# A four-layer graph network on one core: preparation with direct loads, two passes in one block, one scaling on ACT

**Trace summary.** One profiled execution on the slowest core, in us unless ns is written; L12 is line 12 of the kernel. 1 busy time (PEld: TensorE's weight loads), 2 busy tenths in 40 slices (PEclk: granted clock), 3 DMA queues, 4 the chain that ended last, 5 costly groups with the idle time before them and its releaser, 6 DMA issues. The chain is left out here.

```text
span 2803.9 us, 35960 instructions
## 1 busy us (share of the span) xinstructions
PE 1926.8 (69%) x8621; PEld 1175.0 (42%) x8621; DVE 2179.0 (78%) x4431; ACT 1139.3 (41%) x2999; POOL 2011.4 (72%) x1778
## 2 busy tenths in 40 slices
PE   2687886999999688888884777777774445666200
PEld 1566664444444223222232767677674222332100
DVE  2899896788887699999995888888885999787300
ACT  0445453555555566666661343333332112222100
POOL 0777773777776666667655888888886777788787
PEclk9988787999999799999996555555555555555555
DMA  5344443222221211111111333333333763122222
GB/s 178 108 127 126 127 126 89 57 58 61 66 64 43 48 38 42 43 43 48 44 40 32 44 48 44 49 44 49 45 47 73 235 229 112 19 8 12 14 15 15
DMA packets 186567, 189.91 MB, mean 68 GB/s; under 512 B 115137, under 2 KB 125641, under 8 KB 186205
## 3 DMA queue, kind: packets, MB, share of 16 engines
q1 hardware_dynamic: 86137, 136.78, 15.7%
q0 software_dynamic: 100352, 52.39, 15.6%
HBM read 115.05 MB, written 83.20 MB: 71 GB/s over the span
## 5 line engine op out<-in xcount | busy, mean ns | idle before, releaser
L1327 DVE SCALAR_TENSOR_TENSOR l_z<-l_types,relcol,bank 128x2048 f32<-128x2048 f32 x196 | 454.1, 2338 | 15.6 <-PE bank L1451 13.8
L1428 PE MATMUL bank<-l_z,l_wrel 128*64 128x512 f32 x1568 | 382.1, 609 | 94.2 <-DVE l_z L1327 91.2
L1725 PE MATMUL bank<-l_v,l_equal 128*128 128x65 f32 x1568 | 346.0, 419 | 50.2 <-DVE l_equal L1591 26.4
L1563 POOL DMA_INDIRECT sum_table<-l_sums,l_add_ring x196 | 310.3, 1583 | 83.4 <-issue 58.2
L1725 PEld LDWEIGHTS bank<-l_v,l_equal 128*128 128x128 f32 x1568 | 338.2, 332 | 67.9 <-issue 67.9
L676 POOL DMA_INDIRECT out_dram<-slots,last_idx x196 | 306.0, 1561 | 66.4 <-issue 64.6
L671 POOL DMA_INDIRECT slots<-in_x_dram,src_idx x196 | 207.9, 1061 | 168.1 <-issue 127.9
L676 POOL DMA_INDIRECT x_table<-slots,last_idx x196 | 194.9, 994 | 137.8 <-DVE slots L1358 86.0
L676 POOL DMA_INDIRECT x_table<-l_x,last_idx x196 | 202.6, 1034 | 82.4 <-issue 54.4
L671 POOL DMA_INDIRECT slots<-sum_table,src_back x196 | 207.4, 1058 | 65.7 <-issue 53.6
L671 POOL DMA_INDIRECT slots<-x_table,src_back x196 | 200.3, 1022 | 59.6 <-issue 56.2
(11 more groups left out here) (275 smaller groups left out, 4554.0 us busy)
## 6 DMA issues: line engine op xcount, KB each, us to landing
x_table<-res SPq DMA_DIRECT2D x96, 256.0 KB
sum_table<-l_zeros SPq DMA_DIRECT2D x49, 292.5 KB
l_types<-type_row SPq DMA_DIRECT2D x49, 256.0 KB, 3.4
l_key_row<-src_row SPq DMA_DIRECT2D x49, 256.0 KB, 3.9
l_node_sums<-sum_table SPq DMA_DIRECT2D x16, 780.0 KB, 6.1
rows<-in_x_dram SPq DMA_DIRECT2D x48, 256.0 KB
l_outs<-x_table SPq DMA_DIRECT2D x16, 768.0 KB, 8.1
out_dram<-l_outs SPq DMA_DIRECT2D x16, 768.0 KB, 4.0
```

Of the source, the lines that this page charges most:

```text
L1327: vec.scalar_tensor_tensor(out=z[:, n % 2], in0=types[:, g.buf], scalar=k.relcol[:, n * WIDE:n * WIDE + 1], in1=k.bank[g.buf][:, :].unsque ...
L1428: pe.matmul(k.bank[3 + g.buf][at:at + D, :], wrel[:, n, :], z[:, n // WIDE % 2, n % WIDE, :], start=n < 2, stop=n >= PAIRS - 2).then_inc(z ...
L1563: pool.indirect_dma_start(k.sum_table[:, :], bass.IndirectOffsetOnAxis(ap=add_ring[:, g.buf, t:t + 1], axis=0), sums[:, g.buf, t, :], None ...
L1725: mm = pe.matmul(k.bank[5 * g.buf][:, t * (D + 1):(t + 1) * (D + 1)], equal[:, u, t * P:(t + 1) * P], v[:, u, :], start=u == 0, stop=u == ...
```

**Timings so far.**

| what | us |
|---|---|
| median of 3 runs (2796.8 to 2802.58) | 2799.59 |
| profiled execution, its own time | 2806.77 |
| its span | 2803.9 |
| first row load of the dense pass issued | 70.43 |
| last DVE instruction of the dense pass starts | 472.07 |
| PE busy from 240 to 440, of 200 | 163.37 |
| DVE busy in that stretch | 186.01 |
| ACT busy in that stretch | 100.29 |
| POOL busy in that stretch | 150.57 |
| granted TensorE clock in that stretch, share of full | 0.85 |

**Reference program.**

```python
h = jnp.maximum(_layernorm(x, axis=-1), 0.0)
# layer 0: per edge, then summed by target node, then per node
msg_in = jnp.concatenate([h[src], h[dst], edge_attr_32], axis=1)
messages = jax.nn.relu(msg_in @ w_m1 + b_m1) @ w_m2 + b_m2
aggregated = jax.ops.segment_sum(messages, dst, num_segments=NODES)
u = jax.nn.relu(jnp.concatenate([h, aggregated], axis=1) @ w_u1 + b_u1)
x = x + h + u @ w_u2 + b_u2
h = jnp.maximum(_layernorm(x, axis=-1), 0.0)
# layer 1: x + per-relation messages / in_degree + h @ self_weight + bias
# layer 2: attention over edges;  layer 3: mean of messages, relu, layernorm
```

**Change tried.**

1. In `prepare` the index arrays are loaded straight from the inputs into on-chip tiles, with shifts of -1, 0 and 1, and the padding is written by memsets. The copies to the padded tables, except that of the edge attributes, move into the branch for unsorted edges, as do the second loads. The matmul of the sortedness test stands ahead of the eight relation matmuls, the bias splitting on DVE after the array casts. The broadcast load of `same` and the copy of the attributes are awaited in layer 0 rather than at the end of `prepare`.
2. `dense` and `layer0` return their steps, and one block runs them. The first four or five rounds of the edges are put behind the last rounds of the nodes. Layer 0 reuses on-chip buffers of the dense pass, and some of its PSUM banks are exchanged.
3. In the dense pass the first scaling with its ReLU goes from one DVE instruction of 128x512 to eight ACT instructions of 128x64, and the add that reads its result moves to the next round.
4. `EARLY`, the edge groups gathered during the dense pass, goes from 36 to 40.

```diff
-EARLY = 36
+EARLY = 40

-def rounds(eng, groups, skew, step, alone=0):
+def rounds(eng, groups, skew, step, alone=0, begun=0, then=None):
     first = max((skew + 3) // 2, (alone + 1) // 2) * 2
     last = groups // 2 * 2
-    for r in range(first):
+    for r in range(begun, first):
         step(Group(0, r))
     with eng.Fori(first // 2, last // 2) as pair:
         step(Group(pair, 0))
         step(Group(pair, 1))
     for r in range(last, groups + skew):
         step(Group(0, r))
+        if then is not None and r >= groups:
+            then(Group(0, r - groups))

 # prepare, sync
-                sp.dma_start(k.dst_s[1:1 + EDGES, 0].rearrange("(a b) -> a b", a=200),
-                             k.dst.rearrange("(a b) -> a b", a=200)).then_inc(copied, 16)
...
-                sp.wait_ge(copied, 9 * 16)
-                sp.dma_start(cur_i[:, :, :], square(k.dst_s, 1)).then_inc(order_in, 16)
-                sp.dma_start(prev_i[:, :, :], square(k.dst_s, 0)).then_inc(order_in, 16)
+                sp.wait_ge(pads, 7)
+                for to, shift, loaded in ((cur_i, 0, order_in), (prev_i, -1, order_in), (next_i, 1, arrays_in)):
+                    load_square(sp, to, k.dst, shift, loaded)
+                load_square(sp, src_i, k.src, 0, arrays_in)
+                load_square(sp, typ_i, k.etype, 0, arrays_in)
...
-                sp.wait_ge(same_in, 16)

+        def load_square(sp, to, edges, shift, loaded):
+            lead = max(0, -shift)
+            if lead:
+                sp.dma_start(to[0:1, 0, lead:], edges[0:P - lead].unsqueeze(0)).then_inc(loaded, 16)
+            sp.dma_start(to[lead:ROWS, 0, :], edges[lead * P + shift:ROWS * P + shift].rearrange("(q f) -> q f", f=P)).then_inc(loaded, 16)
+            sp.dma_start(to[0:FULL, 1, :], edges[ROWS * P + shift:(ROWS + FULL) * P + shift].rearrange("(q f) -> q f", f=P)
+                         ).then_inc(loaded, 16)
+            sp.dma_start(to[FULL:FULL + 1, 1, 0:REST - shift], edges[EDGES - REST + shift:EDGES].unsqueeze(0)).then_inc(loaded, 16)

 # prepare, tensor
             def _(pe):
+                pe.wait_ge(order_v, 5)
+                pe.matmul(k.bank[4][0:1, 0:1], falls_sum[:, :], ones_col[0:ROWS, :],
+                          start=True, stop=True).then_inc(falls_added, 1)
                 pe.wait_ge(coeff_in, 32)
...
-                pe.wait_ge(order_v, 5)
-                pe.matmul(k.bank[4][0:1, 0:1], falls_sum[:, :], ones_col[0:ROWS, :],
-                          start=True, stop=True).then_inc(falls_added, 1)

 # dense, vector
                     if first:
-                        vec.wait_ge(rooted0, g0.n + 1)
-                        vec.reciprocal(inverse[:, 0, :], roots[:, 0, :]).then_inc(inverted0, 1)
-                        vec.wait_ge(inverted0, g0.n + 1)
-                        scale_rows(vec, ln0, cen0[:, g0.buf], inverse[:, 0, :], cen0[:, g0.buf])
+                vec.wait_ge(rooted0, g0.n + 1)
+                if g0.from_second():
+                    vec.wait_ge(scaled0, ((g0 - 2).n + 1) * NG)
+                vec.reciprocal(inverse0[:, g0.buf, :], roots[:, 0, :]).then_inc(inverted0, 1)
...
-                        vec.tensor_tensor(res0[:, g0.buf], rows[:, g0.buf], cen0[:, g0.buf], ALU.add).then_inc(ln0, 1)
+            g = r - 1
+            if g.within(DG):
+                vec.wait_ge(scaled0, (g.n + 1) * NG)
+                vec.tensor_tensor(res0[:, g.buf], rows[:, g.buf], cen0[:, g.buf], ALU.add).then_inc(added0, 1)

 # dense, scalar, at the end of a round
+            g = r
+            if g.within(DG):
+                act.wait_ge(inverted0, g.n + 1)
+                for j in range(NG):
+                    act.activation(cen0[:, g.buf, j, :], cen0[:, g.buf, j, :], ACT.Relu,
+                                   scale=inverse0[:, g.buf, j:j + 1]).then_inc(scaled0, 1)

 # dense, tensor
-                        pe.wait_ge(ln0, g.n * 5 + 4)
+                pe.wait_ge(scaled0, (g.n + 1) * NG)

 # one block
+def dense_and_layer0(nc, k, nodes, edges):
+    with nc.Block(no_gpsimd_drain=True) as block:
+        @block.sync
+        def _(sp):
+            begin = edges.sync(sp)
+            rounds(sp, DG, 5, nodes.sync(sp), then=begin)
+            rounds(sp, EG, 0, begin, alone=6, begun=5)
...
+        @block.gpsimd
+        def _(pool):
+            unrolled(EARLY, 0, nodes.gpsimd(pool))
+            unrolled(EG, 3, edges.gpsimd(pool))
...
+        @block.vector
+        def _(vec):
+            vec.memset(edges.zeros[:, :, :], 0.0).then_inc(edges.zeroed, 1)
+            begin = edges.vector(vec)
+            rounds(vec, DG, 4, nodes.vector(vec), then=begin)
+            rounds(vec, EG, 5, begin, begun=4)
```

More of the change, by code:

```diff
@@ L229, in build @@
         k.x_gathered = pair_of_sems("x_gathered")
+        k.same_in, k.attr_copied = sem("same_in"), sem("attr_copied")
         prepare(nc, k)
-        dense(nc, k)
-        layer0(nc, k)
+        with ExitStack() as passes:
+            of_nodes = dense(nc, k, passes)
+            of_edges = layer0(nc, k, passes, of_nodes)
+            dense_and_layer0(nc, k, of_nodes, of_edges)
         layer1(nc, k)
@@ L330, in prepare @@
         ranked_out = sem("ranked_out")
-        back = sem("back")
+        back, reloaded = sem("back"), sem("reloaded")
         STEPS = SLOTS // COUNT_CHUNK * 2 + 7
         wide = k.slots[:, 0:SLOTS]
+        FULL = EDGES // P - ROWS
+        REST = EDGES % P
+        def load_square(sp, to, edges, shift, loaded):
[6 more added lines that the diff above has]
+            sp.dma_start(to[FULL:FULL + 1, 1, 0:REST - shift], edges[EDGES - REST + shift:EDGES].unsqueeze(0)).then_inc(loaded, 16)
         def square(a, first=0):
@@ L377, in _ @@
                     sp.dma_start(to, frm).then_inc(weights_in, 16)
+                sp.dma_start(k.attr_s[0:EDGES, :].rearrange("(a b) d -> a (b d)", a=200),
+                             k.attr.rearrange("(a b) d -> a (b d)", a=200)).then_inc(k.attr_copied, 16)
+                sp.dma_start(k.attr_s[EDGES:SLOTS, :], zero_attr[:, :]).then_inc(k.attr_copied, 16)
+                sp.wait_ge(filled, 6)
                 sp.wait_ge(flag_ready, 1)
@@ L382, in _ @@
                 with sp.If(unsorted > 0):
+                    sp.dma_start(k.dst_s[1:1 + EDGES, 0].rearrange("(a b) -> a b", a=200),
+                                 k.dst.rearrange("(a b) -> a b", a=200)).then_inc(copied, 16)
+                    sp.dma_start(k.dst_s[0:1, :].rearrange("a b -> b a"), dst_pad[:, 0:1]).then_inc(copied, 16)
+                    sp.dma_start(k.dst_s[1 + EDGES:SLOTS + 2, :].rearrange("a b -> b a"),
+                                 dst_pad[:, 1:PAD + 2]).then_inc(copied, 16)
+                    sp.dma_start(k.src_s[0:EDGES, 0].rearrange("(a b) -> a b", a=200),
+                                 k.src.rearrange("(a b) -> a b", a=200)).then_inc(copied, 16)
+                    sp.dma_start(k.typ_s[0:EDGES, 0].rearrange("(a b) -> a b", a=200),
+                                 k.etype.rearrange("(a b) -> a b", a=200)).then_inc(copied, 16)
+                    sp.dma_start(k.src_s[EDGES:SLOTS, :].rearrange("a b -> b a"), src_pad[:, :]).then_inc(copied, 16)
+                    sp.dma_start(k.typ_s[EDGES:SLOTS, :].rearrange("a b -> b a"), zero_pad[:, :]).then_inc(copied, 16)
+                    sp.wait_ge(copied, 7 * 16)
+                    sp.wait_ge(k.attr_copied, 32)
+                    sp.wait_ge(arrays_in, 9 * 16)
                     sp.dma_start(wide.bitcast(I32), k.dst_s[1:1 + SLOTS, 0].partition_broadcast(P)).then_inc(wide_in, 16)
@@ L404, in _ @@
                     sp.wait_ge(back, 64)
[L407 to L411, removed]
+                    sp.dma_start(cur_i[:, :, :], square(k.dst_s, 1)).then_inc(reloaded, 16)
+                    sp.dma_start(prev_i[:, :, :], square(k.dst_s, 0)).then_inc(reloaded, 16)
+                    sp.dma_start(next_i[:, :, :], square(k.dst_s, 2)).then_inc(reloaded, 16)
+                    sp.dma_start(src_i[:, :, :], square(k.src_s)).then_inc(reloaded, 16)
+                    sp.dma_start(typ_i[:, :, :], square(k.typ_s)).then_inc(reloaded, 16)
                 sp.wait_ge(arrays_v, 6)
@@ L511, in _ @@
             def _(vec):
+                for a, value in ((cur_i, NODES), (prev_i, NODES), (next_i, NODES), (src_i, NODES), (typ_i, 0)):
+                    vec.memset(a[96:ROWS, 1, :], value).then_inc(filled, 1)
+                vec.wait_ge(filled, 5)
+                vec.memset(prev_i[0:1, 0, 0:1], -1).then_inc(pads, 1)
+                vec.memset(next_i[96:ROWS, 1, P - 1:P], -1).then_inc(pads, 1)
                 vec.memset(zero_attr[:, :], 0.0).then_inc(pads, 1)
@@ L528, in _ @@
                 vec.tensor_scalar(k.relcol[D:P, :], k.relcol[D:P, :], 1.0, None, ALU.add).then_inc(idx_ready, 1)
[L530 to L541, removed]
+                vec.wait_ge(order_in, 7 * 16)
                 vec.tensor_copy(cur[:, :, :], cur_i[:, :, :]).then_inc(order_v, 1)
@@ L600, in _ @@
```

(247 more changed lines are left out.)

769 lines of the change are left out of this document (290 added, 479 removed).

**After the run.** Slower: a run takes 2.7% more time than it did.

The changed kernel takes 2875.23 us (median of 4 runs, 2874.57 to 2875.9), the kernel before 2799.74 us in the same comparison: a ratio of 1.027, 95% interval 1.0257 to 1.0283. It is slower by 75.5 us. The profiled execution has a span of 2872.4 us, against 2803.9. That of the kernel before was a long one: it took 2806.77 us, 7 above the median. So the differences between the two traces add up to 68.5 us, 7 less than the medians differ, and a stretch is known to a few us only.

The account below looks back on a forecast made before the run. The changed part was taken as a string of three stages, savings reaching the end whole unless POOL or the granted clock takes them back: 2799.6 - 19 (preparation) - 20 (boundary) + 1 = 2761 us, range 2737 to 2783.

Parts of the forecast that it names:

- Dense pass: Dense pass rounds: DVE frees only about 0.16 us of a 7.29 us dependence loop; 0 to +3 us in all.
- ACT's scaling: Dense pass, ACT: eight instructions take 1.96 us in 2.33 us idle, ending some 0.3 us later; the two nearly cancel.
- Preparation: Before the dense pass: 16 direct load issues of about 0.4 us, relation matmuls near 15 us, index transposes near 29; -19 us.
- Boundary between the dense pass and layer 0: Dense pass to layer 0: 7 us for the barrier and 13 for overlapping draining and filling rounds; -20 us.
- POOL: Dense pass, POOL: 32 more gathers, 40 us, about its idle time before layer 0; 0 to 2 us.
- The sum: Whole kernel: 2799.6 - 19 - 20 + 1 = 2761 us.
- The way to the other side: Dense pass: ACT's instructions take 2.7 us, longer loop adds 39 us, overlap gives nothing; 2813 us; chance of slower 0.03.

**Why the prediction was wrong.**

The main cause of the slowdown is the two-buffer row tile of the dense pass, held one round longer. The scaling moved to ACT, where it ends late in the round, so the add that reads both the scaled rows and the raw rows moved to the next round, and the load of group r may start only after the add of group r-2. Each round then contained a whole load: DVE waited 107.7 us in 48 rounds, and a round went from 7.78 to 9.55 us. It was shown from both sides. With the row buffer of the changed kernel freed early by a second load of x, ACT still scaling, the time fell from 2875.2 to 2793.4 us. With the late release alone put into the kernel before, nothing on ACT, the time rose from 2797.7 to 2889.3 us.

Point by point:

- **Dense pass, forecast 0 to +3 us, measured +84.9.** This is the step that failed. The forecast followed the loop from h0t (the transposed rows that ACT copies for the matmuls) through the roots, the ReLUs, the matmuls and the transposes, and asked where ACT's eight instructions fit. It treated the row load as free. It had been: before, the buffer came free a full round ahead. The whole diff had the new wait (the load waits on the add, the add waits on ACT and stands in the next round), but the step counted only work and data dependences, not who frees the buffer. A release-to-reuse loop was left out: 0.2 us from the add's end to the issue, 2.9 to the row sum's start, and DVE's 6.5 us to the end of its own add, 9.6 us in all. The Trainium skill, in "DMA: Bandwidth & Descriptors" (section on the anatomy of one DMA), puts a fixed cost of about 2.0 us on a transfer whatever its size, measured on GpSimd's path, plus the bytes over 436 GB/s; an estimate from that page for 256 KB is 2.6 us. The trace agrees in size, for a load that SP issued: 2.86 us from the issue to the row sum.
- **ACT's scaling, forecast nearly to cancel, measured +0.56 us in a round at full clock.** The eight instructions took 2.00 us. The forecast had 1.96; with its own 0.245 from start to start and 0.34 for the last one it is 2.06. Mis-sized was what follows: PE's transposes began 0.37 us after the last one ended, 0.50 us after PE had finished its matmuls, and the round was 7.85 us against 7.29. The forecast's own terms, 0.3 us later and 0.16 freed, make 7 us over 49 rounds and not 0 to 3. Taking the scaling off DVE took 32 us of busy time from it (338.2 to 306.0) and did not shorten the pass: with the buffer freed early and ACT scaling it took 382.9 us, with the scaling on DVE 374.7 in one version and 367.7 in another, so 8 to 15 us less. Yet the kernel as a whole was no slower with ACT scaling, 2793.4 us against 2796.9 with the scaling put back on DVE and the same 40 early groups, as the latter lost its 8 us again in layer 0 (449.7 us against 441.7).
- **Preparation, forecast -19, measured -9.85 in the trace.** The mechanism was right and the size was off. The forecast let sixteen direct index loads take 0.4 us each to issue. That term was mis-sized: five of the sixteen held SP's queue for 1.78 to 2.38 us each, the bias loads began at 16.50 us and not near 8, and the relation matmuls ran from 22.93 us, 1.8 earlier than before. What was gained came from the transposes, which no longer waited for second loads behind those matmuls (they began at 36.72 us against 47.58). The new preparation alone made the kernel before 4 to 11 us faster.
- **Boundary between the dense pass and layer 0, forecast -20, measured -9.2 net.** From the last row sum to layer 0 it was 17.8 us less, but layer 0 itself took 8.6 more. The sharing of its first rounds with the last ones of the dense pass may account for a part: the version with scaling on DVE and 36 early groups took 20.6 us less at the boundary and 3.5 more in layer 0, 17.1 net. In that version layer 0 began at a granted clock of 0.95, in the changed kernel at 0.75, both over 34 us. What the rest is stays open.
- **POOL, forecast 0 to +2.** In the changed kernel this did not show: the dense pass had become long enough for 32 more gathers, and POOL stood idle for 71.94 us before the first scatter. With the scaling back on DVE the term was far too small: with 36 early groups in place of 40 the kernel was 19.5 us faster (2777.4 against 2796.9). With 40 groups POOL went from the last gather straight to the first scatter, and DVE waited 3.63 us for it; with 36 it stood idle for 13.33 us. The forecast set the extra 40 us against idle time that the earlier start of layer 0 was about to use up. It counted the same idle time twice. By which way the 19.5 us came is shown only in part: layer 0 was 8.4 us shorter and the dense pass 7.0, at a granted clock of 0.90 against 0.86, and whether the gathers or the clock did it stays open.
- **The sum** took +1 for the dense pass and POOL together, where the middle of their own ranges gives 2.5; this is small beside the rest.
- **The way to the other side** that the forecast named, 2813 us, was slower ACT instructions and a longer loop through the scaling. It was the wrong mechanism, and the measured time lay 62 us beyond it.

**What to carry to other kernels.**

When a reader of a buffer is moved to a later round, follow the buffer back to whoever refills it. Here a tile with two buffers allowed one round of holding, and one more put the whole load into every round. Ask it in the diff by listing, for each wait of a DMA queue, which instruction now signals it and in which round that stands. When two stages are overlapped, the idle time of an engine between them shrinks (POOL's from 40.2 us to 13.3 with the same 36 early groups), so work can't be moved into all of it as well. And a difference of a few us between two traces needs the medians beside it: here one trace was 9 us above its median and the other 7 below, and 16 us of difference between them were 1 us between the medians.

**What the runs showed that was not expected.**

- Five of the sixteen direct index loads held SP's queue for 1.78 to 2.38 us, while the others took 0.24 to 0.61. What made them long was not tried.
- Traffic was no limit in the dense pass: with x loaded twice it moved 153 GB/s in place of 103, and ran 75.6 us shorter.
- The granted clock of the dense stretch was 0.81 where every round waited for its load (in the changed kernel, and in the kernel before with late loads alone), 0.87 in the kernel before, and 0.92 with the second load. Between 0.86 and 0.90 the same dense code took 374.7 and 367.7 us. What moved it is not shown.
- Without the scaling on ACT and with 36 early groups, the rest of the change is worth 21 us: 2777.4 against 2798.6 us of the kernel before, ratio 0.9926, interval 0.9906 to 0.9947.
